# Sorted-attention scores and value products on row tiles of 64, one head's queries or one bucket's keys at a time

**Profiler page.** One profiled execution on the slowest core, in us unless ns is written; L12 is line 12 of the kernel. 1 busy time (PEld: TensorE's weight loads), 2 busy tenths in 40 slices (PEclk: granted clock), 3 DMA queues, 4 the chain that ended last, 5 costly groups with the idle time before them and its releaser, 6 DMA issues.

```text
span 490.7 us, 10963 instructions; the slowest of 8 cores (487.8 to 490.7 us)
## 1 busy us (share of the span) xinstructions
PE 471.5 (96%) x3583; PEld 401.4 (82%) x3583; DVE 331.6 (68%) x602; ACT 280.3 (57%) x506; POOL 112.8 (23%) x103
## 2 busy tenths in 40 slices
PE   7699999999999999999999999999999999999995
PEld 7478888897989989898887888888788888888874
DVE  4448768898879868697672423777667766776674
ACT  2436536747578574775776355555555555455533
POOL 5017603303140040400151123222322222222200
PEclk9879999999999999999999999999999999999999
DMA  8932400100100010011030111111112111210002
GB/s 209 321 92 74 111 12 1 47 2 2 44 21 27 1 45 2 1 47 44 1 87 8 37 44 43 48 61 44 43 43 66 44 43 45 64 44 23 0 3 86
DMA packets 12726, 24.28 MB, mean 49 GB/s; under 512 B 1152, under 2 KB 5376, under 8 KB 12544
## 3 DMA queue, kind: packets, MB, share of 16 engines
q1 hardware_dynamic: 12096, 22.42, 15.2%
q10 hardware_dynamic: 576, 1.17, 0.9%
HBM read 20.44 MB, written 1.05 MB: 44 GB/s over the span
## 4 chain that ended last, share of the span: by engine, by line
PE 84%; DVE 7%; issue 3%; ACT 3%; DMA 1%; DVEq 0%; POOL 0%; ACTq 0%; POOLq 0%
PE ps L587 23%; PE ps L589 22%; PE ps L588 22%; PE ps L671 5%; PE ps L749 3%; PE ps L701 2%; PE ps L726 2%; PE ps L734 2%; DMA xb<-in_x 1%; DVE pr L1120 1%; ACT qz L932 1%; DVE rmax L1118 1%; DVE stats L1030 1%; PE ps L716 1%; PE ps L773 1%
## 5 line engine op out<-in xcount | busy, mean ns | idle before, releaser
L990 ACT ACTIVATE slots_l<-ps,consts 128x512 f32<-128x512 f32 x80 | 55.0, 688 | 94.0 <-PE ps L589 93.1
L572 POOL TENSOR_TENSOR mixed_l<-rows_x,mixed_h 128x512 fp32r<-128x512 f32 x40 | 51.8, 1296 | 171.7 <-ACT mixed_h L981 171.7
L1243 DVE TENSOR_TENSOR slots_l<-slots_l 128x512 f32<-128x512 f32 x64 | 44.3, 692 | 55.1 <-ACT slots_l L990 55.1
L1249 DVE TENSOR_TENSOR wl<-slots_l,wh 128x512 fp32r<-128x512 f32 x80 | 54.9, 686 | 30.5 <-ACT wh L1001 30.5
L587 PE MATMUL ps<-wh,mixed_h 128*128 128x512 f32 x160 | 63.1, 394 | 2.0 <-DVE wl L1249 1.9
L587 PE MATMUL ps<-xh,mixed_h 128*128 128x512 f32 x160 | 62.7, 392 | 0.0
L588 PE MATMUL ps<-wl,mixed_h 128*128 128x512 f32 x160 | 62.5, 391 | 0.0
L589 PE MATMUL ps<-wh,mixed_l 128*128 128x512 f32 x160 | 62.5, 391 | 0.0
L589 PE MATMUL ps<-xh,mixed_l 128*128 128x512 f32 x160 | 62.4, 390 | 0.0
L588 PE MATMUL ps<-xl,mixed_h 128*128 128x512 f32 x160 | 62.3, 389 | 0.0
L893 ACT ACTIVATE kv<-ps 64x256 f32<-64x256 f32 (+1 forms) x72 | 39.8, 622 | 28.0 <-PE ps L589 27.7
(11 more groups left out here) (147 smaller groups left out, 948.4 us busy)
## 6 DMA issues: line engine op xcount, KB each, us to landing
rows_x<-in_block_w SPq DMA_DIRECT2D x40, 256.0 KB, 2.6
wst<-in_pair_w SPq DMA_DIRECT2D x8, 512.0 KB, 4.1
rows_x<-slots_l SPq DMA_DIRECT2D x32, 64.0 KB
featw<-in_feat_w SPq DMA_DIRECT2D x1, 1536.0 KB, 17.9
slots_l<-in_x SPq DMA_DIRECT2D x2, 512.0 KB, 13.0
acc<-in_own SPq DMA_DIRECT2D x1, 1024.0 KB, 20.3
out<-acc SPq DMA_DIRECT2D x4, 256.0 KB, 2.3
consts<-in_consts ACTq DMA_DIRECT2D x1, 566.0 KB, 13.0
```

Of the source, the lines that this page charges most:

```text
L572: nc.gpsimd.tensor_tensor(ffn_l[:, k % SLOTS, :], stage[:, k % SLOTS, :], ffn_h[:, k % SLOTS, :].bitcast(F32), ALU.subtract).then_inc(bloc ...
L990: nc.scalar.activation(hid[:, n % 2, :], psum("h", k, t), ACT.Silu, bias=bias[:, k:k + 1]).then_inc(*free_of(("h", k, t)))
L1243: nc.vector.tensor_tensor(src, src, cwb[:, r % 2, t * FT:(t + 1) * FT], ALU.mult).then_inc(hid_scaled, 1)
L1249: nc.vector.tensor_tensor(gw[:, n % 2, :], hid[:, n % 2, :], gh[:, n % 2, :].bitcast(F32), ALU.subtract).then_inc(g_ready, 1)
```

**Starting point.**

| | before |
|---|---|
| time, median of 3 runs | 492.87 us (492.43 to 492.9) |
| profiled execution: time, span of its slowest core | 492.2 us, 490.7 us |
| PE busy | 471.5 us, 96% of the span |
| VectorE, ScalarE, GpSimd busy | 68%, 57%, 23% |
| chain of waits that ended last: PE | 84% of the span |
| scores of sorted pairs (L726), 384 records | mean 225 ns |
| values of sorted pairs (L749, from `ptz`), 384 records | mean 225 ns |

**Reference program.**

```python
xn = layernorm(x)                                  # (4, 2048, 256)
q, k, v = heads(xn @ w_q), heads(xn @ w_k), heads(xn @ w_v)   # 16 heads of 64, 64 buckets of 32 tokens
# heads 0-3: local attention, a bucket's queries on three neighbouring buckets
# heads 4-15: sorted attention
R = softmax(relu(concat(bq.sum(2), bk.sum(2)) @ sort_w))      # (buckets, buckets)
bk2 = concat([R @ bk, bk])                         # 32 mixed keys and the bucket's own 32
bv2 = concat([R @ bv, bv])
attn2 = softmax(einsum('buie,buje->buij', bq, bk2) * 64 ** -0.5)   # 32 queries x 64 keys a bucket
sink_out = einsum('buij,buje->buie', attn2, bv2)
out = concat([local_out, sink_out]) @ w_out + b_out
y = x + out + ffn(xn)                              # 64 routed experts (8 chosen) and 2 shared
```

**Patch.** The sorted pairs' queries go unpadded into `q_plain`, a view of the same buffer, and the turned probabilities unpadded into `pts`. A score product takes 64 rows (one head), 32 columns of weights and 64 moving columns; the two heads' scores go to two banks, and both banks are filled in one step. A value product takes 64 rows (one bucket's keys), 64 columns of weights and 32 moving columns; the values of a pair go to two full banks instead of four half-used ones, in one step at the place of the first. ScalarE evicts queries and probabilities in one 128-row instruction each instead of two of 64 rows, and the output's halves are written through a strided view. The local pairs stay as they were.

```diff
                   ("kv", p, 1, 0), ("kv", p, 1, 1), ("q", p, 0), ("pt", prev, 0), *mix[0], ("pt", prev, 1), ("pv", prev, 0), ("pv", prev, 1), *mix[1]]
 
         if p % 2 == 0:
-            s += [("sorted", p, 0), ("pv", prev, 2), *mix[2], ("sorted", p, 1), ("pv", prev, 3), *mix[3],
+            outs = [[("pv", prev, k)] if prev < LOCAL_PAIRS else [] for k in (2, 3)]
+            s += [("sorted", p, 0), *outs[0], *mix[2], ("sorted", p, 1), *outs[1], *mix[3],
                   ("op", prev, 0), ("sorted", p, 2), ("op", prev, 1), ("op", prev, 2), ("sorted", p, 3), ("splitwo", p)]
         else:
             s += [m[0][0], m[1][0], m[0][1], ("kv", p, 0, 0), m[0][2], m[0][3], m[1][1], ("kv", p, 0, 1), m[1][2], m[1][3],
                   ("kv", p, 1, 0), ("kv", p, 1, 1), ("q", p, 0), ("pt", prev, 0), ("sorted", p, 0), ("pt", prev, 1), ("pv", prev, 0), ("pv", prev, 1),
-                  ("sorted", p, 1), *([("b2",)] if p + 1 == PAIRS else []), ("pv", prev, 2), ("pv", prev, 3), ("sorted", p, 2), *first[0],
+                  ("sorted", p, 1), *([("b2",)] if p + 1 == PAIRS else []), ("sorted", p, 2), *first[0],
                   ("op", prev, 0), ("op", prev, 1), ("sorted", p, 3), ("op", prev, 2), ("splitwo", p)]
         s += [("ldp", p + 2)] if p + 2 < PAIRS else []
         s += [("splitw", p + 1)] if p + 1 < PAIRS else []
...
     last = PAIRS - 1
     m = [softmax(last, n) for n in range(2)]
     between = {0: [m[0][0], m[0][1], m[1][0], m[1][1], m[0][2], m[0][3], m[1][2], m[1][3]],
-               3: [("pt", last, 0), ("pt", last, 1)], 4: [("pv", last, 0), ("pv", last, 1)], 5: [("pv", last, 2), ("pv", last, 3)],
+               3: [("pt", last, 0), ("pt", last, 1)], 4: [("pv", last, 0), ("pv", last, 1)],
                6: [("op", last, 0), ("op", last, 1)], 7: [("op", last, 2), ("op", last, 3)]}
     order = [(k, t) for k in range(BLOCKS - 2) for t in range(FTILES)]
     order += [(k, t) for t in range(FTILES) for k in range(BLOCKS - 2, BLOCKS)]
...
 
 
         qz = sb("qz", [P, OWN_B, 2, W])
+        q_plain = qz[:].rearrange("p u h q -> p (u h q)")[:, 0:OWN]
         kv = [sb(f"kv{i}", [P, 2 * (OWN + W)]) for i in range(2)]
         still = kv[0][:, 0:P]
         kv_beside = [x[:].rearrange("p (n t) -> p n t", n=2)[:, :, 0:W] for x in kv]
...
         xflat = xb[:].rearrange("p n d -> p (n d)")
         pt = xflat[:, 0:4 * BANK]
         yt = xflat[:, 0:DC * OWN].rearrange("p (m t) -> p m t", m=DC)
-        ptz = sb("ptz", [P, OWN_B // 2, 2, 2 * W])
+        pts = sb("pts", [P, 2, OWN_B // 2, W])
         aoh = sb("aoh", [P, OWN], F32R)
         aol = sb("aol", [P, OWN], F32R)
         rt = sb("rt", [P, DUOS, P])
...
                     moves[h ^ side].append(move)
             return moves
 
+        def outputs_of(p, k):
+
+            if p < LOCAL_PAIRS:
+                return aoh[:, k * D:(k + 1) * D], aol[:, k * D:(k + 1) * D], psum("pv", p, k)[:, 0:D]
+            hi, lo = (x[:].rearrange("p (w r q) -> p r w q", r=2, q=W)[:, k] for x in (aoh, aol))
+            return hi, lo, psum("pv", p, k).rearrange("p (w q) -> p w q", q=W)
+
         def load_x(eng, k):
 
             n = slice(X_PARTS[k].start, X_PARTS[k].stop)
...
                 nc.gpsimd.tensor_tensor(ffn_l[:, k % SLOTS, :], stage[:, k % SLOTS, :], ffn_h[:, k % SLOTS, :].bitcast(F32),
                                         ALU.subtract).then_inc(block_split, 1)
 
-            nc.gpsimd.memset(qz[:], 0.0)
-            nc.gpsimd.memset(ptz[:], 0.0).then_inc(q_zeroed, 1)
+            nc.gpsimd.memset(qz[:], 0.0).then_inc(q_zeroed, 1)
             does = dict(norm=norm, seed=seed, splitw=splitw, splitwo=splitwo, mul=mul, w=w)
             for step in SCHEDULE:
                 if step[0] in does:
...
                 full(last, "v2", p, i)
 
             def scores(p, n):
+                if p in SINKS:
+                    sorted_scores(p, n)
+                    return
                 outp = psum("s", p, n)
                 wait_free("s", p, n)
-                if p < LOCAL_PAIRS:
-                    wait_evicted(pe, "q", p, n * FTILES // 4)
-                    wait_kv(p, n)
-                    pe.wait_ge(masks_ready, 1)
-
-                    at = {0: 0, 3: 2}.get(n, 1)
-                    pe.matmul(outp, identr[:], lmask[:, at:at + 4, :].rearrange("p w k -> p (w k)"), start=True, stop=False)
-                    for j in range(4):
-                        w = 4 * n + j
-                        last = pe.matmul(outp[:, j * P:(j + 1) * P], qz[:, 2 * w:2 * w + 2].rearrange("p u h q -> p (u h q)"),
-                                         kv[0][:, window(w)],
-                                         start=False, stop=j == 3)
-                else:
-                    wait_evicted(pe, "q", p, n)
-                    wait_kv(p, n)
-                    for j in (4 * g + i for g in range(4) for i in (0, 2, 1, 3)):
-                        u = 16 * n + j
-                        jj = j // 2 % 2
-                        at = (j // 4 * 2 + j % 2) * 2 * W
-                        last = pe.matmul(outp[jj * DH:(jj + 1) * DH, at:at + 2 * W], qz[:, u].rearrange("p h q -> p (h q)"),
-                                         kv[0][:, u * 2 * W:(u + 1) * 2 * W], start=True, stop=True)
+                wait_evicted(pe, "q", p, n * FTILES // 4)
+                wait_kv(p, n)
+                pe.wait_ge(masks_ready, 1)
+
+                at = {0: 0, 3: 2}.get(n, 1)
+                pe.matmul(outp, identr[:], lmask[:, at:at + 4, :].rearrange("p w k -> p (w k)"), start=True, stop=False)
+                for j in range(4):
+                    w = 4 * n + j
+                    last = pe.matmul(outp[:, j * P:(j + 1) * P], qz[:, 2 * w:2 * w + 2].rearrange("p u h q -> p (u h q)"),
+                                     kv[0][:, window(w)],
+                                     start=False, stop=j == 3)
                 full(last, "s", p, n)
+
+            def sorted_scores(p, n):
+
+                if n == 1:
+                    return
+                for s in range(2):
+                    wait_free("s", p, s)
+                    wait_evicted(pe, "q", p, s)
+                wait_kv(p, n)
+                for j in range(BANK // (2 * W)):
+                    for b in range(P // W):
+                        u = 2 * (4 * (j // 2) + b) + j % 2
+                        last = [pe.matmul(psum("s", p, s)[b * W:(b + 1) * W, j * 2 * W:(j + 1) * 2 * W], q_plain[half(s), u * W:(u + 1) * W],
+                                          kv[0][half(s), u * 2 * W:(u + 1) * 2 * W], start=True, stop=True) for s in range(2)]
+                for s in range(2):
+                    full(last[s], "s", p, s)
 
             def turn_probs(p, n):
                 wait_free("pt", p, n)
...
                 full(last, "pt", p, n)
 
             def outputs(p, k):
+                if p in SINKS:
+                    sorted_outputs(p, k)
+                    return
                 outp = psum("pv", p, k)
                 wait_free("pv", p, k)
                 wait_evicted(pe, "v2", p, k)
-                wait_evicted(pe, "pt", p, k if p < LOCAL_PAIRS else k // 2)
+                wait_evicted(pe, "pt", p, k)
                 for j in range(4):
                     w = 4 * k + j
                     for s in range(2):
-                        if p < LOCAL_PAIRS:
-                            probs = pt[:, w * P:(w + 1) * P].rearrange("p (u h q) -> p h u q", u=2, h=2)[:, s]
-                        else:
-                            probs = ptz[:, w, :, s * W:(s + 1) * W]
+                        probs = pt[:, w * P:(w + 1) * P].rearrange("p (u h q) -> p h u q", u=2, h=2)[:, s]
                         last = pe.matmul(outp[half(s), j * 2 * W:(j + 1) * 2 * W], v2[:, w, half(1 - s)], probs, start=True, stop=True)
                 full(last, "pv", p, k)
 
+            def sorted_outputs(p, k):
+
+                if k == 1:
+                    return
+                for r in range(2):
+                    wait_free("pv", p, r)
+                    wait_evicted(pe, "pt", p, r)
+                for n in range(4):
+                    wait_evicted(pe, "v2", p, n)
+                for w in range(OWN_B // 2):
+                    for s in range(2):
+                        last = [pe.matmul(psum("pv", p, r)[half(s), w * W:(w + 1) * W], v2[half(r), w, half(1 - s)], pts[half(r), s, w],
+                                          start=True, stop=True) for r in range(2)]
+                for r in range(2):
+                    full(last[r], "pv", p, r)
+
             def out_product(p, k):
                 wait_free("op", p, k)
-                wait_evicted(pe, "pv", p, k)
+                for r in [k] if p < LOCAL_PAIRS else range(2):
+                    wait_evicted(pe, "pv", p, r)
                 pe.wait_ge(wo_split, p + 1)
                 cols = slice(DC * QKV, PAIR_W)
                 for j in range(2):
...
                 wait_full(act, "q", p, i)
                 if (p, i) == (0, 0):
```

(17 more changed lines are left out.)

**Predicted.** TensorE, busy 96% of the span, was taken to bound the kernel. A new wait of 5.5 us, less 2.7 for scores and 3.5 for fewer blocks, gave -0.7 us: 492.0 us, range 486 to 501.

**After the run.** Run time went up by 2.3%.

The changed kernel takes 503.87 us (501.88 to 504.33), against 492.65 us for the kernel before on the same chip: a ratio of 1.0226, with a 95% interval of 1.0203 to 1.0250. That is 11.2 us slower, on the side that the forecast of 492.0 us had the lower chance for, and outside its range of 486 to 501 us.

What follows compares the result with a forecast made beforehand.

Steps and rivals of the forecast that it cites:

- the price of this wait: Value products waiting for the second probability eviction: about 1 us at five pairs, slightly more behind the sorted projection, 5.5 us.
- The four mixing evictions: ScalarE's order ahead of the second probability eviction: evictions 1.2 us sooner than 207.03, the second probability eviction ending near 206.5.
- The sum: Whole kernel: 5.5 us of new wait, less 2.7 for scores and 3.5 for fewer blocks, gives -0.7 us.
- The tiles' pace: Sorted pairs on TensorE: value records about 15 ns, 1.9 us a pair; score records 11 ns, 1.4 us.
- the forecast's way to slower: Value products: 64 by 64 tiles not overlapping beyond two, 29 ns a record, 3.7 us a pair, kernel about 503 us.
- The gain that was forecast: TensorE's shorter work: 2.7 us from scores over six pairs, about 3.5 us from fourteen blocks fewer.

**Why the prediction was wrong.**

**The main cause.** The kernel became 11.2 us slower because the value products, now one step at the place of the first old one, wait there for the second probability eviction: five waits of 1.67 to 1.80 us, 8.7 us on the slowest core, and behind such pauses TensorE's granted clock falls to 0.50 for some microseconds, 6.6 us of lost clock on average over the cores. With the value products moved one block of work later, and nothing else changed, the kernel took 496.75 us, 7.1 us less. With that wait alone put into the old kernel it took 508.04 us against 492.61, and with the same wait filled with products whose results are thrown away 503.73 us; the 4.3 us between the two are the clock. The step of the forecast that failed is the price of this wait: it had 5.5 us for the wait and nothing for the clock behind it.

**The wait: right place, too small.** The forecast found the wait, its cause in ScalarE's order (the second eviction stands behind four mixing evictions or a sorted projection's), its five pairs and its absence at the last one. It sized it at 1 us, or 5.5 us in all; it measured 1.7 to 1.8, or 8.7. It was a little longer behind the mixing evictions (1.8) than behind the sorted projection's (1.7), where the forecast had it the other way round. Two things were missed. The four mixing evictions were taken as 1.2 us earlier than before, some 1.0 us behind the start of the mixing block (205.83 - 2.07 - 202.79); they can't start before the first mixing products are there, and started 1.4 us behind it (143.27 against 141.86), after ScalarE had idled 0.65 us; at the other three pairs it idles 0.78 to 0.84 us for the sorted projection in the same way. And between the eviction's end and the first value record lie 0.56 us (182.85 to 183.41 at one pair), where the old kernel with the wait put in has 0.14 (186.81 to 186.95). The new step has four more waits, for the value evictions, behind the one that blocks; that they take the difference is likely, but was not tried.

**The clock: no term at all.** The sum took a waited microsecond for a microsecond. In the trace of before TensorE hardly pauses in these stages, so nothing there showed the fall: the clock stands at full from 80 to 300 us on all cores. It follows the pause, not the tiles: with the old tiles and the wait put in it falls (4.5 us lost on average), with that wait filled it does not fall once. Where it falls with the new tiles and without the long wait (1.1 us lost on average with the values one block later), it does so behind other pauses.

**The tiles' pace: right.** Four tiles of 64 by 64 were forecast at 15 ns a record and took 14.4; eight of 64 by 32 were forecast at 11 ns and took 9.7. The block of scores and the value transposes together went from 4.04 us (166.01 to 170.05 before) to 3.12 (169.20 to 172.32 after). So the forecast's way to slower, value tiles that don't overlap, gave about the right time (503 us) for a reason that isn't there: the block was to take 3.7 us and takes 2.07 at full clock. The gain that was forecast seems to have come: between 80 and 300 us TensorE's idle time grew by 12.5 us a core (14.7 against 2.1) and 6.6 us of clock are missing, 19.1 us in all, while the spans of the cores grew by 11.1 us on average. That leaves, as an estimate, some 8 us of shorter work, where the forecast had 6.2.

**Smaller terms left out.** The scores of a pair now wait for both halves of the queries, 0.24 us at six pairs, 1.4 us. And TensorE pauses for want of anything that the profile shows ("issue"), 1.8 to 5.6 us on the cores of the changed kernel, 3.2 on average, none before. With the new scores alone in the old kernel the time is unchanged (492.90 us): these pauses (2.6 to 3.8 us), the clock that falls behind them on three cores and the wait for queries eat what the shorter blocks save. The pauses lie in or just behind the dense blocks, 128 records in 1.5 to 2 us, and the instruction queue made 31 fetches (0.51 MB) before, 34 with the scores alone and 37 (0.61 MB) after, some 16 KB each; so instructions that come too late are the likely reason. The Trainium skill ("Runtime: NRT & Kernel Launch", "Instruction fetch mechanics") says that instructions are streamed in blocks of 16 KiB and that the cost of crossing into the next block is mostly hidden; the fetch sizes agree, while the pauses of up to 2.74 us here would not be hidden ones. No run took the fetches away, so this stays an argument.

**What is left.** With the values one block later the kernel is still 4.1 us slower than before. Its pauses between 80 and 300 us sum to about 10.4 us a core, against 5.9 with the scores alone at 492.90 us. The 4.4 us between them are about 2.0 of "issue" pauses, 1.4 of output products that wait for the values' low part, and 0.9 of waits that remain at the values. No run took these away, so this is an account of the traces and not shown by experiment.

**What to carry to other kernels.**

When several small steps are merged into one, the merged step waits for the last of all their inputs: look at what is ahead of that input in the evicting engine's order, and put the step a block of work later. On an engine that is busy without gaps, price a new pause above its own length, since the clock behind it can cost a third as much again (11.5 us of waits cost 15.4 here) or more (in the changed kernel 8.0 us of added waits came with 6.6 us of lost clock). Twice as many records at half the time each are not free either: in the dense blocks of small records TensorE paused here for 1.8 to 5.6 us a core, likely for want of instructions.

**What had not been expected of the hardware.**

A pause of 1.7 us was enough for the clock to fall, though not each time: of the five such waits on the slowest core of the changed kernel three were followed by a fall (at 146, 183 and 214 us), while the 128 value records at 120.11 and 250.44 us took 2.07 us, at full clock, behind waits of 1.69 and 1.67. The cores differ in which of the five it is, and the lost clock ranges from 5.1 to 10.2 us with the same program. In all seven traces every fall between 80 and 300 us lies in or within some 2 us behind a pause of TensorE, whatever the pause was for; the shortest with a fall behind it lasted 1.32 us.

Eight row and column tiles of plain float32 start a record every 9.7 ns, weight load included, three times as fast as the two column tiles before (29 ns).
